# Token scatters moved ahead of the attention gathers, and landing waits inside the gathers

## What was changed

The token rows of nine batches are loaded into nine buffers of their own, each with its own semaphore. They lie in the space of the gathered keys and values and of the products, which nothing uses before the first gather. Their 36 scatters are issued one after another, with a wait for all earlier landings at every sixth, and all must have landed before the first gather. The other 14 tiles go one in each batch of the pair network, two scatters between the gathers of its two tiles, so that a batch has 52 paced operations, 54 before. Inside a tile's 25 gathers, GpSimd waits at the 6th, 12th, 18th and 24th until all gathers issued before it for this tile have landed.

```diff
--- before.py
+++ after.py
@@ -194,6 +194,14 @@
         rstd = part(2 * HALVES, 2)
         neg_half = part(HALVES)
         assert taken[0] <= attn_base + TOPK * 2 * KD
+        FIRST_PUT = 9
+        early_rows = []
+        taken[0] = attn_base
+        for i in range(FIRST_PUT):
+            if i == TOPK * 2 * KD // (HALVES * D):
+                taken[0] = prod_at
+            early_rows.append(part(HALVES * D, HALVES))
+        assert taken[0] <= prod_at + TOPK * (KD + 2 * HEADS)
         taken[0] = attn_base + TOPK * 2 * KD
         logits = part(NT * E, NT)
         best = part(NT * E, NT)
@@ -313,6 +321,7 @@
         qkv_saved = sem("qkv_saved")
         kv_stored = sem("kv_stored")
         staged = sem("staged")
+        early_staged = [sem(f"early_staged{i}") for i in range(FIRST_PUT)]
         xT1_kept = sem("xT1_kept")
         slots_zeroed = sem("slots_zeroed")
         route_step = sem("route_step")
@@ -395,6 +404,7 @@
         ROWS_AHEAD = 2
         LAG = 3
         GATHER_AT = 9
+        IN_A_ROW = 6
         PREP = 2 * CT
         SM = JC + 1
         SLOTS_S = NCH * SM
@@ -511,14 +521,18 @@
             sp.wait_ge(route_done, 1)
             sp.wait_ge(xn_spilled, 16 * NB)
 
-            def stage(b):
-                sp.dma_start(xstage[:, :, :], xn_dram[:, ds(b * HALVES, HALVES), :]).then_inc(staged, 16)
-                sp.dma_start(istage[:, :], slot_put[:, ds(b * (HALVES * 2), HALVES * 2)]).then_inc(staged, 16)
+            for i in range(FIRST_PUT):
+                sp.dma_start(early_rows[i], xn_dram[:, i * HALVES:(i + 1) * HALVES, :]).then_inc(early_staged[i], 16)
+
+            def stage(i):
+
+                sp.dma_start(xstage[:, 0, :], xn_dram[:, ds(i + FIRST_PUT * HALVES, 1), :].rearrange("p o d -> p (o d)")).then_inc(staged, 16)
+                sp.dma_start(istage[:, 0:2], slot_put[:, ds((i + FIRST_PUT * HALVES) * 2, 2)]).then_inc(staged, 16)
 
             stage(0)
-            with sp.Fori(1, NB) as b:
-                sp.wait_ge(scattered, b * (16 * 2 * HALVES))
-                stage(b)
+            with sp.Fori(1, NT - FIRST_PUT * HALVES) as i:
+                sp.wait_ge(scattered, i * 32 + 16 * 2 * HALVES * FIRST_PUT)
+                stage(i)
 
 
             sp.wait_ge(batch_copied, NB)
@@ -661,16 +675,27 @@
                 if op % EVERY == 0:
                     wait_alone(pool, "pool", l2_done, b * BSTEPS + (BSTEPS + GATHER_AT + op * BSTEPS // ROW))
 
-            def scatter_batch(b, before=None):
-
-                wait_alone(pool, "pool", staged, b * 32 + 32)
+            def put(rows, slots):
+
+                pool.indirect_dma_start(out=slot_dram, out_offset=bass.IndirectOffsetOnAxis(ap=slots, axis=0), in_=rows, in_offset=None,
+                                        bounds_check=SLOTS - 1, oob_is_err=False).then_inc(scattered, 16)
+
+            def scatter_early(i):
+
+                wait_alone(pool, "pool", early_staged[i], 16)
                 for h in range(HALVES):
                     for k in range(2):
-                        if before is not None:
-                            pace(before, TOPK + 2 * h + k)
-                        pool.indirect_dma_start(
-                            out=slot_dram, out_offset=bass.IndirectOffsetOnAxis(ap=istage[:, 2 * h + k:2 * h + k + 1], axis=0),
-                            in_=xstage[:, h, :], in_offset=None, bounds_check=SLOTS - 1, oob_is_err=False).then_inc(scattered, 16)
+                        n = (i * HALVES + h) * 2 + k
+                        if n and n % IN_A_ROW == 0:
+                            wait_alone(pool, "pool", scattered, 16 * n)
+                        put(early_rows[i][:, h, :], slot_put[:, n:n + 1])
+
+            def scatter_tile(b):
+
+                wait_alone(pool, "pool", staged, b * 32 + 32)
+                for k in range(2):
+                    pace(b, TOPK + k)
+                    put(xstage[:, 0, :], istage[:, k:k + 1])
 
             held = {}
 
@@ -698,6 +723,8 @@
                 for r in rows:
                     if r and r < paced:
                         pace(b, h * (ROW - TOPK) + r)
+                        if r % IN_A_ROW == 0:
+                            wait_alone(pool, "pool", gathered[h], b * (16 * TOPK) + 16 * r)
                     if r >= paced and t >= NT - 4:
                         hold(*gather_turn(t, r))
                     pool.indirect_dma_start(
@@ -733,20 +760,19 @@
 
             GATHER_GROUP = {NT - 3: 0, NT - 2: 16, NT - 1: 32}
             IN_GROUPS = 13
-            EARLY = 5
             EVERY = 1
-            ROW = HALVES * TOPK + 4
-            for b in range(EARLY):
-                scatter_batch(b)
-            for h in range(HALVES):
-                gather_tile(0, h, True, TOPK)
-            with pool.Fori(1, NB - EARLY + 1) as b:
+            ROW = HALVES * TOPK + 2
+            for i in range(FIRST_PUT):
+                scatter_early(i)
+
+            wait_alone(pool, "pool", scattered, 16 * 2 * HALVES * FIRST_PUT)
+            gather_tile(0, 0, True, TOPK)
+            scatter_tile(0)
+            gather_tile(0, 1, True, TOPK)
+            with pool.Fori(1, NB - 2) as b:
                 gather_tile(b, 0, False, TOPK)
-                scatter_batch(b + (EARLY - 1), b)
+                scatter_tile(b)
                 gather_tile(b, 1, False, TOPK)
-            with pool.Fori(NB - EARLY + 1, NB - 2) as b:
-                for h in range(HALVES):
-                    gather_tile(b, h, False, TOPK)
             gather_tile(NB - 2, 0, False, 0)
 
             wait_alone(pool, "pool", gathered[0], (NB - 1) * (16 * TOPK))
```

## The computation

```python
# attention, per batch: every pair (i, j) of tokens goes through a small network
xn = layernorm(layernorm(x)) * gamma + beta
h = xn @ W1.T                                            # 256 x 128
pair = relu(h[i] - h[j] + b1); pair = relu(pair @ W2.T + b2)
sim[i, j] = pair @ W3.T + b3                             # diagonal set to 0
top_idx = top_k(sim, 25)                                 # 25 keys for each token
attn = softmax(q k / sqrt(2)) over those 25 keys only    # 32 heads of 2
x + (attn @ v) @ Wout.T + bout
# experts: 8 experts, 2 for each token, capacity 1280 slots each
buf = zeros(8, 1280, 256).at[expert, pos].set(layernorm(x)[token], mode='drop')
y = weighted sum of the 2 expert outputs of each token  +  shared MLP
```

## Baseline

| | |
|---|---|
| time, median of 3 runs | 1798.24 us (1796.74 to 1801.56) |
| profiled execution, its time | 1794.36 us |
| profiled execution, span of the profile | 1792.6 us |
| TensorE (PE) busy | 1636.2 us, 91% |
| VectorE (DVE) busy | 1495.8 us, 83% |
| ScalarE (ACT) busy | 1443.7 us, 81% |
| GpSimd (POOL) busy | 1090.3 us, 61% |
| gathers of keys and values, line 703 | 800 in 857.9 us, 1072 ns each |
| scatters of tokens, line 671 | 64 in 86.6 us, 1354 ns each |

### Profiler output for the unedited kernel

One profiled execution on the slowest core, in us unless ns is written; L12 is line 12 of the kernel. 1 busy time (PEld: TensorE's weight loads), 2 busy tenths in 40 slices (PEclk: granted clock), 3 DMA queues, 4 the chain that ended last, 5 costly groups with the idle time before them and its releaser, 6 DMA issues.

```text
span 1792.6 us, 30725 instructions
## 1 busy us (share of the span) xinstructions
PE 1636.2 (91%) x9092; PEld 747.9 (42%) x9092; DVE 1495.8 (83%) x4205; ACT 1443.7 (81%) x2787; POOL 1090.3 (61%) x1009
## 2 busy tenths in 40 slices
PE   7999998998989889898889898989999998998998
PEld 6732222222222222222222222222222698987887
DVE  6886788988888989898898888889999588867777
ACT  5699988898988988888889898889999777843342
POOL 3204666776667676776677777766666634365555
PEclk9999999999999999999999999999999999999999
DMA  5712111111112111212111111111311266433333
GB/s 183 249 57 66 54 38 43 55 48 51 55 43 58 43 54 44 55 43 55 44 53 49 50 55 45 50 42 41 93 41 35 83 201 200 151 120 90 104 109 106
DMA packets 79355, 136.90 MB, mean 76 GB/s; under 512 B 22513, under 2 KB 44913, under 8 KB 79217
## 3 DMA queue, kind: packets, MB, share of 16 engines
q0 software_dynamic: 31744, 69.27, 14.1%
q1 hardware_dynamic: 47472, 65.93, 11.3%
HBM read 95.24 MB, written 39.85 MB: 75 GB/s over the span
## 4 chain that ended last, share of the span: by engine, by line
PE 37%; ACT 33%; DVE 12%; issue 7%; another core or an unknown queue 3%; DMA 1%; SPq 0%; ACTq 0%; DVEq 0%
ACT arena L1056 18%; PE ps L870 17%; PE ps L908 14%; ACT arena L1104 13%; DVE arena L1301 5%; PE ps L882 5%; DVE hTs_low L1657 1%; DVE arena L1475 1%; DMA arena<-slot_inputs 1%; PE ps L925 1%; DVE arena L1465 1%; DVE arena L1445 0%; DVE idx L1432 0%; DVE arena L1681 0%
## 5 line engine op out<-in xcount | busy, mean ns | idle before, releaser
L703 POOL DMA_INDIRECT arena<-kv_rows,gidx x800 | 857.9, 1072 | 468.3 <-issue 219.5
L870 PE MATMUL ps<-arena,w2t 128*64 128x512 f32 x4096 | 961.9, 603 | 86.9 <-ACT arena L1104 57.4
L1104 ACT ACTIVATE arena<-ps,b 128x1024 f32<-128x1024 f32 x512 | 626.2, 1225 | 126.7 <-PE ps L870 70.4
L870 PEld LDWEIGHTS ps<-arena,w2t 128*64 128x64 f32 x4096 | 292.0, 137 | 745.0 <-issue 680.0
L1301 DVE TENSOR_SCALAR arena<-h_now 128x256 f32<-128x256 f32 x1184 | 373.4, 371 | 79.9 <-PE ps L870 43.8
L1301 DVE TENSOR_SCALAR arena<-arena 128x256 f32<-128x256 f32 x1184 | 368.8, 368 | 66.1 <-PE ps L870 35.9
L1056 ACT ACTIVATE arena<-ps,h_now 128x256 f32<-128x256 f32 x864 | 373.2, 604 | 0.0
L1056 ACT ACTIVATE arena<-ps,arena 128x256 f32<-128x256 f32 x756 | 329.4, 613 | 0.0
L882 PE MATMUL ps<-arena,w3win 128*32 128x512 f32 x2048 | 247.6, 601 | 27.4 <-issue 15.0
L882 PEld LDWEIGHTS ps<-arena,w3win 128*32 128x32 f32 x2048 | 53.7, 110 | 215.8 <-issue 157.0
L671 POOL DMA_INDIRECT slot_inputs<-xstage,istage x64 | 86.6, 1354 | 84.7 <-issue 58.3
(11 more groups left out here) (156 smaller groups left out, 2028.8 us busy)
## 6 DMA issues: line engine op xcount, KB each, us to landing
arena<-kv_rows,gidx POOLq DMA_INDIRECT x800
slot_inputs<-arena SPq DMA_DIRECT2D x16, 640.0 KB, 3.9
arena<-slot_inputs SPq DMA_DIRECT2D x40, 256.0 KB
slot_outputs<-arena SPq DMA_DIRECT2D x40, 256.0 KB
arena<-in_L_attn_x_dram SPq DMA_DIRECT2D x16, 256.0 KB, 3.0
xn_rows<-arena SPq DMA_DIRECT2D x16, 256.0 KB, 3.9
xstage<-xn_rows SPq DMA_DIRECT2D x16, 256.0 KB
arena<-in_L_attn_x_dram SPq DMA_DIRECT2D x8, 512.0 KB
```

The source lines that it names most:

```text
L703: pool.indirect_dma_start(out=kvg[:, h, r, :], out_offset=None, in_=kv_dram, in_offset=bass.IndirectOffsetOnAxis(ap=gidx[:, h, r:r + 1], a ...
L870: last = nc.tensor.matmul(ps_l2(n)[v * G2:(v + 1) * G2, u, :], w2t[:, :], r1[:, n % R1, 4 * u + 2 * v:4 * u + 2 * v + 2, :], start=True, s ...
L1104: nc.scalar.activation(r2[:, n % R2, :].rearrange("p (u n) -> p u n", u=2), ps_l2(n), ACT.Relu, bias=b2[:, 0:1]).then_inc(r2_done, 1)
```

## Forecast, written ahead of the run

The prediction took GpSimd, at up to 84 us a batch, to become the bound from 700 to 1100 us. The start's +9 us and the batches' +1 to +13 us, taken as +10, gave 1808 us, 80% range 1780 to 1834 us.

## Timing with the edit

The edit cost 7.4% of the run time.

| | before | changed |
|---|---|---|
| time, median of 10 runs each | 1797.49 us | 1930.8 us (1922.29 to 1936.61) |
| ratio to before, 95% interval | | 1.0739 (1.0708 to 1.0769) |
| span of the profiled execution | 1792.6 us | 1931.8 us |
| TensorE busy | 1636.2 us | 1644.4 us |
| VectorE busy | 1495.8 us | 1476.8 us |

The account below looks back on a forecast made before the run.

Parts of the forecast that it names:

- the start: Before the first gather: 36 scatters with six landing waits end near 200 us, delaying the first tile; about +9 us, never made up.
- what would bound the stretch: From 700 to 1100 us: GpSimd, needing up to 84 us a batch where one takes 83 us, becomes the bound.
- The 3.4 us a batch for two scatters taken out: In each batch of the pair network: two scatters fewer on GpSimd, 2 x 1.7 = 3.4 us less work.
- the slack of some 6 us: At the first tile: some 6 us taken off a delay of about 15 us, leaving about +9 us.
- GpSimd then needs up to 84 us a batch: Pair network: about 75 us of GpSimd work, less 3.4 us, plus up to 12.4 us for eight landing waits.
- The landing wait: Inside a tile's gathers: a landing ends 1.85 us after issue, 1.55 us over the usual gap; eight waits a batch.
- +1 us in each of 13 batches: Pair network: GpSimd as bound adds 1 us a batch, or somewhat less where landing waits fall into turn waits.
- +10 us in all: Whole kernel: the start's +9 us and the batches' about +1 to +13 us, taken together as +10 us.
- The way to the other side: Pair network: landing waits mostly hidden, batches near 80 us, about -25 us; with the start's +9, 1782 us. Faster: 0.31.

## Review

### Why the prediction was wrong

It forecast 1808 us, 10 us slower, with 1780 to 1834 us as the range; the kernel took 1930.8 us against 1797.5 us. The direction and the mechanism were right and the size was off by a factor of thirteen.

**The cause.** The changed kernel waits four times in each tile's 25 gathers until everything in flight has landed; call such a wait a drain. They make GpSimd's work for a batch 92.3 us long, where a batch took 83.1 us (means of the thirteen intervals in the middle, here and below). Without those waits, all else kept, the kernel took 0.986 of the time before in place of 1.074. The kernel before with only those waits added took 1.057, with batches of 92.4 us. With as many waits in the changed kernel, each for gathers at least six back, it took 0.986 too. So the drains are the cause, and the moved scatters aren't, but for the 8.9 us at the start told below.

**Right: what would bound the stretch.** The forecast was that GpSimd would come to bound the pair network, since VectorE needs a tile's gathers before its attention. From 700 to 1100 us GpSimd was then busy 256.2 us and idle 142.2 us, 8 pauses a batch among them, with no time left; VectorE stood 82.2 us before nine tiles. The 3.4 us a batch for two scatters taken out was right as well, within half a microsecond: the two that stay take 1.17 us each and 0.3 us between them.

**Right: the start.** 36 scatters ahead of the first gather were to cost about 9 us. The first gather went out at 201.9 us, 11.2 us later than before, VectorE stood 12.45 us before the first tile, and the interval between the first two batches grew from 75.4 to 84.3 us, 8.9 us. Part of this is luck: the slack of some 6 us that the forecast took off was worked out from no row. It is also the lack of spare time that makes the loss stay: without the waits between the gathers the first interval is 85.5 us, and the second 78.3 us where it was 87.6 us in the kernel before.

**Wrong: "GpSimd then needs up to 84 us a batch".** It needed 92.3 us. Two terms were mis-sized. The landing wait was taken as 1.85 us, the idle time after one single gather late in the kernel, 1.55 us over the usual gap, so 8 x 1.55 = 12.4 us a batch. After six gathers in a row the pauses are 2.48 us on average (34 of them in 400 us), 2.2 us over the gap: 8 x 2.2 = 17.6 us a batch and not 12.4, so 5 us more. And a gather was taken to stay at 1.06 us; it went to 1.14 us, 50 x 0.08 = 4 us a batch. 84 + 5 + 4 = 93 us, within 1 us of what the batches take.

**Wrong: "+1 us in each of 13 batches".** This is where the factor arises. The loss was the difference of two nearly equal numbers, 84 and 83 us. An error of a tenth in the first, which the rows allowed, makes 9 us out of 1 us; thirteen batches then lose 120 us, and the range had no room for it. The forecast also took +10 us in all where its own terms gave +10 to +22 us, the lowest value of its sum. In the last interval VectorE still stands 12.1 us before the last tile that has the waits; it lost 8.5 us more: 8.9 + 120 + 8.5 = 137 us.

**What makes a gather long.** In the changed kernel most gathers take 0.95 us; the long ones lie beside long operations of VectorE. One of them and the next, by GpSimd's timeline, and then VectorE's:

```profile
255.70 3.76 POOL L730 DMA_INDIRECT arena<-kv_rows,gidx  x1 [2.31 <-DMA arena<-kv_rows,gidx]
259.77 1.88 POOL L730 DMA_INDIRECT arena<-kv_rows,gidx  x1 [0.30 <-PE ps L896]
```

```profile
253.68 3.23 DVE L1327 TENSOR_SCALAR arena<-arena 128x256 f32<-128x256 f32 x12
256.83 1.81 DVE L1491 TENSOR_TENSOR arena<-arena 128x1600 f32<-128x1600 f32 x1
258.56 1.01 DVE L1327 TENSOR_SCALAR arena<-arena 128x256 f32<-128x256 f32 x3
259.49 1.34 DVE L1501 TENSOR_TENSOR arena<-arena 128x1152 f32<-128x1152 f32 x1
```

The first ends at 259.46 us, 0.82 us after VectorE's product on line 1491 does (258.64 us), and the second at 261.65 us, 0.82 us after the sum on line 1501 (260.83 us). From 700 to 1100 us nine gathers beside the product and nine beside the sum end 0.82 to 0.84 us after it; four that began 0.25 us ahead of a product were done in 0.95 us. What holds the first gather before the product starts isn't settled by these rows. From 700 to 1100 us the gathers took 244.5 us where 214 at 0.95 us are 203 us. The Trainium skill, SBUF — State Buffer, "SBUF: two separate sides", says that VectorE and GpSimd share a port pair, which a VectorE operation with two inputs in SBUF holds for the whole instruction against a GpSimd operation that reads SBUF. The trace agrees for the 18 gathers, which take their row numbers from SBUF, by the fixed 0.82 to 0.84 us. A VectorE that stands still for a tile and then has everything to catch up meets GpSimd more often; that it is the stops that bring the two together was not tried, and it is doubtful: the kernel without the waits has gathers of 1.13 us too, where it has time for them, and the kernel before with the waits added has gathers of 1.09 us.

**The way to the other side** that the prediction named, waits mostly hidden and the batches at the pace of about 80 us, didn't come about with the waits. With the waits gone it did in part at most: 0.986 is a gain of 0.7 to 2.1%, from a few executions on one chip, where the kernel before was 1.2% slower than in the main comparison. Its batches of 82.9 us on average aren't the 80 us of that forecast.

**What stays open.** Fewer drains didn't cost what a limit of GpSimd's work alone would give. With waits after 12 and after 24 of the 25 gathers the ratio was 1.033 and the middle batches took 88.8 us, though GpSimd still had to wait for its turns; with only the one after 24 it was 1.021 and 86.1 us, and VectorE stood 52.8 us in all; with only the one after 12 it was 1.008 and 83.5 us, and it stood 0.8 us. The late pause clearly reaches VectorE with nothing to make it up. Why both together cost more than the two alone, and whether the early pause costs anything, the runs don't settle, since kernels of different chips and a spread of about 2% are compared there.

### What to carry to other kernels

- Where an engine feeds others with indirect DMAs and is occupied nine tenths of the time, price every wait for "all landed so far" at the full way from issue to semaphore, 2.2 us here, times the number of such waits, and set the sum against the engine's spare time. If the sum comes near it, the forecast needs a wide range to the slow side: beyond the limit the whole excess counts in every round.
- If the number in flight has to be held down, wait for an older group on a semaphore of its own. Four such waits a tile cost nothing that could be measured here (1801.0 us against 1803.8 us with none), where four drains added to the kernel before cost 5.7%.
- A pause right before the last gather of a tile reaches the consumer; one with half of the tile's gathers behind it was made up in the trace (VectorE stood 52.8 us in all with the one, 0.8 us with the other).

### What the hardware showed

- **A landing.** Of the 34 pauses of GpSimd from 700 to 1100 us, after gathers of 64 KB each (128 rows of 512 bytes), 31 are 2.3 to 2.5 us and three 2.9 to 3.4 us, in a stretch where the DMA engines are busy 15%. The Trainium skill, DMA: Bandwidth & Descriptors, "Anatomy of one DMA — SWDGE (gpsimd) path", puts the fixed part of such a DMA at about 2.0 us, most of it the receipt of the last write; the trace agrees roughly: counted from the end of the last gather's issue, 31 of the pauses are 0.3 to 0.5 us above that.
- **TensorE's clock.** VectorE stops at 883.5 us to wait for gathers, and TensorE at 888.8 us, for want of VectorE's rows. The stretches around it (start:end, length, busy us (count) of PE, PEld, DVE, ACT, POOL; granted clock of PE, share of the DMA engines, GB/s), and TensorE's timeline:

```profile
884.00:888.00 4.00, 4.00 (x22) 1.36 (x20) 0.00 (x0) 4.00 (x9) 1.59 (x2) 1.00 0.18 49
888.00:892.00 4.00, 0.80 (x4) 0.00 (x0) 1.20 (x1) 4.00 (x10) 3.11 (x3) 1.00 0.15 51
892.00:896.00 4.00, 1.90 (x6) 0.67 (x8) 4.00 (x8) 1.65 (x3) 3.39 (x3) 0.67 0.17 47
896.00:900.00 4.00, 4.00 (x18) 0.70 (x18) 4.00 (x12) 2.17 (x3) 3.04 (x4) 0.50 0.32 84
...
904.00:908.00 4.00, 4.00 (x22) 1.16 (x22) 3.98 (x8) 4.00 (x9) 3.39 (x3) 1.00 0.07 23
```

```profile
894.10 3.68 PE L896 MATMUL ps<-arena,w2t 128*64 128x512 f32 x8 [5.30 <-DVE arena L1327]
897.72 3.13 PE L908 MATMUL ps<-arena,w3win 128*32 128x512 f32 x16
...
907.79 1.92 PE L908 MATMUL ps<-arena,w3win 128*32 128x512 f32 x16
```

After 5.3 us of idleness the granted clock is 0.50, the level of 1.2 GHz, and the next 16 matmuls with W3 take 3.13 us where they take 1.92 us at full clock. The mean of 0.91 from 300 to 1300 us, 0.99 before, goes with such stops: TensorE waited 21 times there for VectorE, 162.5 us in all. It isn't a cause of its own: GpSimd set the pace, and TensorE's busy time over the whole span grew by 8 us only.
